# GpSimd waits at the end of its program for its last scatter-adds

### Which function is being tuned?

```python
x = x + conv(_ln_c(x), w3, w7, w15, w_mix)     # three causal depthwise convolutions, mixed by w_mix
t = tokens(x)                                  # 2048 tokens of 512 features
# 8 experts, hidden size 1024; each token goes to its 2 best experts
h = silu(einsum('nf,efh->enh', ln(t), w1)) * einsum('nf,efh->enh', ln(t), w3)
y = einsum('enh,ehf->enf', h, w2)
t = t + einsum('enf,ne->nf', y, full_w)        # full_w: the two gates of a token, else 0
```

### What was edited?

After everything else in its program, and outside the branch on `late_any`, GpSimd waits for both `y_st` semaphores to reach 16 * 2 * 8. Nothing else differs.

```diff
@@ -633,6 +633,8 @@
                         pool.sem_inc(late_go, 1)
                         pool.nop()
                 pool.nop()
+            for n in range(2):
+                pool.wait_ge(y_st[n], 16 * 2 * E)
 
         @block.scalar
```

### Where does the old version spend its time?

The page is one execution under the profiler, slowest core; times in us unless marked ns, Lnnn a source line. Parts: engine busy times, 40 slices in busy tenths (PEclk is TensorE's granted clock), DMA queues, the critical chain, the costliest instruction groups (busy, mean ns, idle before and its releaser), DMA issues.

```text
span 749.8 us, 9501 instructions
## 1 busy us (share of the span) xinstructions
PE 713.2 (95%) x3466; PEld 581.4 (78%) x3467; DVE 386.2 (52%) x796; ACT 326.2 (43%) x530; POOL 312.2 (42%) x292
## 2 busy tenths in 40 slices
PE   3999999889999699999999999999999999999995
PEld 2777888778996478877887887778788878878884
DVE  6889657658483416731554454246516544552410
ACT  5777555556551325332434433344434334443311
POOL 5236311102087355435732764282448327541002
PEclk9999999899999899999999999999999999999998
DMA  7436777692161643064408423721654183252013
GB/s 253 67 66 112 152 170 151 138 364 86 19 225 53 207 109 123 24 201 110 133 19 258 110 76 89 209 90 69 190 123 137 32 257 103 74 154 30 3 16 43
DMA packets 56979, 90.83 MB, mean 121 GB/s; under 512 B 8880, under 2 KB 42032, under 8 KB 50784
## 3 DMA queue, kind: packets, MB, share of 16 engines
q1 hardware_dynamic: 45728, 71.64, 31.5%
q0 software_dynamic: 10480, 18.06, 12.5%
q10 hardware_dynamic: 720, 0.46, 0.2%
HBM read 64.11 MB, written 17.63 MB: 109 GB/s over the span
## 4 chain that ended last, share of the span: by engine, by line
PE 78%; DVE 7%; POOL 5%; ACT 4%; issue 3%; DMA 3%; POOLq 0%; ACTq 0%; DVEq 0%
PE bank L1088 19%; PE bank L1089 19%; PE bank L1090 19%; PE bank L940 4%; PE bank L941 3%; PE bank L942 3%; POOL xg L545 2%; PE bank L1011 2%; PE bank L962 2%; DVE w_lo L356 2%; POOL gate_row L526 1%; ACT w_hi L351 1%; DVE bn L1273 1%; PE bank L1163 1%; PE bank L955 1%
## 5 line engine op out<-in xcount | busy, mean ns | idle before, releaser
L1088 PE MATMUL bank<-xT_hi,w_hi 128*128 128x512 f32 (+1 forms) x498 | 187.9, 377 | 0.0
L1089 PE MATMUL bank<-xT_lo,w_hi 128*128 128x512 f32 (+1 forms) x498 | 187.8, 377 | 0.0
L1090 PE MATMUL bank<-xT_hi,w_lo 128*128 128x512 f32 (+1 forms) x498 | 187.7, 377 | 0.0
L545 POOL DMA_INDIRECT xg<-xn_rows,block_i x112 | 120.3, 1075 | 97.5 <-DVE bank L1548 66.2
L539 POOL DMA_INDIRECT out_x<-y,dst_i x40 | 75.6, 1890 | 171.3 <-DMA out_x<-y,dst_i 108.4
L1563 DVE TENSOR_TENSOR h<-bank,h 128x512 f32<-128x512 f32 (+1 forms) x64 | 42.3, 661 | 151.6 <-PE bank L1090 151.0
L356 DVE TENSOR_TENSOR w_lo<-w_raw,w_hi 128x2048 fp32r<-128x2048 f32 x46 | 105.2, 2286 | 17.8 <-ACT w_hi L351 17.8
L1088 PEld LDWEIGHTS bank<-xT_hi,w_hi 128*128 128x128 f32 x498 | 93.5, 188 | 17.1
L1090 PEld LDWEIGHTS bank<-xT_hi,w_lo 128*128 128x128 f32 x498 | 93.5, 188 | 16.9
L1089 PEld LDWEIGHTS bank<-xT_lo,w_hi 128*128 128x128 f32 x498 | 93.5, 188 | 16.9
L1088 PE MATMUL bank<-w_hi,hT_hi 128*128 128x512 f32 x242 | 94.9, 392 | 0.0
(11 more groups left out here) (209 smaller groups left out, 952.3 us busy)
## 6 DMA issues: line engine op xcount, KB each, us to landing
w_raw<-in_units SPq DMA_DIRECT2D x46, 1024.0 KB, 5.9
joint<-xs_parts SPq DMA_DIRECT2D x64, 128.0 KB, 3.8
out_x<-XT SPq DMA_DIRECT2D x17, 256.0 KB, 3.7
XT<-in_x SPq DMA_DIRECT2D x16, 256.0 KB, 6.8
xn_rows<-xnb SPq DMA_DIRECT2D x16, 256.0 KB, 2.5
raw_front<-in_units SPq DMA_DIRECT2D x2, 1024.0 KB, 8.9
xg<-xn_rows,block_i POOLq DMA_INDIRECT x112
gate_row<-gate_rows,gate_i POOLq DMA_INDIRECT x40
```

The costliest lines, as they stand in the source:

```text
L545: pool.indirect_dma_start(out=blocks, out_offset=None, in_=xn_blocks, in_offset=bass.IndirectOffsetOnAxis(ap=index, axis=0)).then_inc(land ...
L1088: pe.matmul(bank, stationary[0], moving[0], start=start, stop=False)
L1089: pe.matmul(bank, stationary[0], moving[1], start=False, stop=False)
L1090: return pe.matmul(bank, stationary[1], moving[0], start=False, stop=stop)
```

### How long did it take before?

| | |
|---|---|
| time, median of 3 | 752.77 us (751.9 to 753.19) |
| profiled execution, its own time | 751.59 us |
| its span | 749.8 us |
| PE busy | 713.2 us (95%) |
| GpSimd busy | 312.2 us (42%), 292 instructions |
| indirect adds to `out` (L539) | 40, 75.6 us busy, mean 1890 ns |

### What happened to the run time?

Run time stayed within half a per cent, up by 0.31%.

The kernel after the change took 754.57 us (median of 8 runs, 753.17 to 756.68), the kernel before 752.46 us in as many. The ratio is 1.0031 with a 95% interval of 1.0018 to 1.0044: by this ratio slower by 2.3 us, 1.4 to 3.3 (the medians differ by 2.1 us).

What follows compares the result with a forecast made beforehand. GpSimd's closing DRAIN was taken to bound the end, then SyncE at 748.9 if it became short. Between 0.6 us gained and 0.1 us lost, the middle, 0.3 us less, gave 752.5 us, range 751.5 to 754.6.

Steps and rivals of the forecast that it cites:

- What bounds the end: At the end of the span, GpSimd's closing DRAIN ends last, at 749.5, 0.6 us after SyncE is done at 748.9.
- Where the DRAIN would start: At the program's end, the change moves the start of GpSimd's DRAIN from 743.7 to about 747.7, behind the landing.
- What the DRAIN is: GpSimd's closing DRAIN of 5.8 us waits for its software DMA; with the add landed, almost nothing to 1.9 us remains.
- The middle between two bounds: At the span's end, between 0.6 us gained and 0.1 us lost, the middle was taken: 0.3 us less, 752.5 us.
- The term of 1.9 us: Most that GpSimd's closing DRAIN would last behind the landing; 747.7 + 1.9 = 749.6, so 0.1 us lost.
- The way to the other side: Closing DRAIN of fixed length, starting 4.0 us later, ends at 753.5: 756.7 us; slower by over 0.2% had chance 0.20.

### Why the prediction failed

**The main cause.** The change makes the kernel 2.3 us slower (1.4 to 3.3) because GpSimd's closing DRAIN carries 4.8 us of work of its own. Before, that work began 3.1 us ahead of the landing of the last add (at 744.5, the landing at 747.6), and now it starts only after the landing. It is work left over from the indirect DMAs that GpSimd issues (clean-up, below), 204 in the kernel; its other work leaves nothing that shows, as a DRAIN with 50 other instructions and two gathers since the one before took 227 ns. With the wait kept and one DRAIN added in an idle stretch 50 us earlier, the closing DRAIN fell from 4844 to 378 ns and the kernel took 750.9 us, where the changed kernel took 754.5 us on the same chip.

**What bounds the end: right.** The prediction said that GpSimd's DRAIN, and not SyncE, ends last, by 0.6 us. With the wait kept and the DRAIN left out, the stretch from the start of the last add to the end of the span went from 10.1 to 6.2 us, under the 6.9 us of the kernel before.

**Where the DRAIN would start: right.** Forecast for about 747.7, measured at 747.7.

**What the DRAIN is: wrong, and this decided the sign.** The prediction read TensorE's DRAIN of 3.2 us, which ends with its matmuls, as proof that GpSimd's 5.8 us were a wait for the add in flight, and gave what is left behind the landing between nothing and 1.9 us. It measured 4.8 us. A DRAIN can be such a wait: in a run with DRAINs spread over the program, the closing one, with only 7 DMAs issued since the DRAIN before, lasted 4.3 us and ended just behind the landing of the last add. But in the kernel before, that wait was hidden under longer work. Three multiplications placed between the last add and the DRAIN, with no wait, moved its start to 0.9 us ahead of the landing, and it still took 4842 ns. Had the landing ruled, its end would have stayed 1.9 us behind the landing; it came at 751.5, 3.9 us behind. That the two overlap is shown for the end of this kernel and not as a rule: in the run with DRAINs spread over the program, a DRAIN right behind the issue of an add, with 53 DMAs since the DRAIN before, lasted until 2.2 us behind that add's landing, where about 4.3 us of clean-up (an estimate from the 4.4 us after 54) would have ended about 1 us ahead of it.

**The middle between two bounds: a mis-sized term.** The prediction took 0.3 us off, the middle of bounds of 0.6 us gained and 0.1 us lost. Both bounds rest on the failed step. The term of 1.9 us measured 4.8, and with it the sum is 747.7 + 4.8 = 752.5 for the DRAIN's end, 3.0 us later than before: the traced value. The measured 2.3 and 2.7 us of two series have intervals (1.4 to 3.3 and 1.1 to 4.2) that hold it. That the measured 754.57 us still lies in the range of 751.5 to 754.6 us, at its very edge, is luck: the sum behind it had the wrong sign.

**The way to the other side: near the mechanism, too large.** The prediction named a DRAIN whose length does not depend on the landing, with 5.8 us and 756.7 us in all (756.8 by its own terms, 4.0 us on the 752.77 us it started from). The 5.8 us hold about 0.8 us in which the add's own instruction was still running (743.7 to 744.5), which had to pass in either kernel. The other 5.0 us are near the 4.8 us measured behind the landing. With 4.8 us the DRAIN's end moves by 3.0 us, which gives 752.5 + 3.0 = 755.5 us. Nor is the length fixed. It was 46 ns with nothing issued since the last DRAIN, 124 ns after one add, 227 ns after two gathers, 4.4 us after 54 DMAs and 7.2 us after 87. With all 204 behind it and no earlier DRAIN it was 4.8 us, so it does not simply grow with the count: at the 80 ns of the smaller counts, 204 would take some 16 us (an estimate).

The Trainium skill, "VectorE: DVE Perf Modes", section "The DRAIN you can't avoid", tells of boilerplate DRAINs of about 12 ns on all five engines, which the runtime puts ahead of a kernel and behind it. The closing DRAINs here are the block's own, as GpSimd's went away with a switch of the block. Of these SyncE's (7 ns) and ScalarE's (8 ns) are of that size in the trace of the changed kernel, and GpSimd's took 4844 ns, so one engine's closing DRAIN says nothing of another's.

**What stays open.** What the DRAIN does in those 4.8 us no row shows, nor why 204 DMAs leave less than 87. Some indirect DMAs take 1 to 2 us longer to issue than others of their kind (in the kernel before, adds of 2.9 to 3.7 us beside the usual 1.56), which could be clean-up paid in part while issuing; that was not tested. The traces do not bear it out: a dozen such issues lie among the 87 DMAs ahead of the DRAIN of 7.2 us, and it still took about 80 ns for each of the 87. The Trainium skill, "DMA: Bandwidth & Descriptors", section "SWDGE vs HWDGE vs iDMA", says that for DMAs issued from GpSimd, cores of that engine write the descriptors into rings in SBUF; clean-up of such rings would fit, and no run here shows it.

### What carries over to other kernels?

A wait that another engine already makes is not free on a second engine, if that engine has work behind it that ran beside the transfer. Ahead of the end of a program, look at each engine's closing DRAIN: its start and its length, against the landing of the last transfer. Where GpSimd has issued many indirect DMAs, a DRAIN in an idle stretch of that engine before the last few takes the clean-up off the end: it made the kernel with the wait 3.6 us faster, and 0.17% faster than the one without the wait (0.02 to 0.33%). With every add landed, leaving out GpSimd's closing DRAIN took as much off the stretch from the last add to the end (10.1 to 6.2 us), but whether other kernels can do without it was not tested.

### What did the runs show that I had not expected?

- GpSimd's queue runs ahead of the engine into a DRAIN: put directly behind the last add, it began at 741.9, before the add's own record at 742.09. What stands behind it in the queue is held meanwhile: a read of a flag that otherwise starts beside the last add (at 742.7 in the kernel before) started at 748.8, and the stretch from the last add to the end grew by 1.4 us over the kernel before.
- Two profiled executions of the changed kernel had spans of 752.7 and 750.7 us with the same 10.1 us from the last add to the end and the same 4844 ns of DRAIN. The 2 us of difference lie ahead of the last add, so a change of a few tenths of a per cent at the end of a program is better read from that stretch than from two spans.
